# Causal masks added by VectorE instead of TensorE, and the transpose of each cell's row maxima issued one job later

## What was changed

Five things. (1) In layer a, the four mask matmuls of each masked job are gone; each of the two slots is signalled right after its own product. VectorE adds the mask instead: for a masked job the maximum is taken by the combined add-and-maximum instruction that layer c uses, with `MASK` (512 wide, bfloat16, -3e38 above the diagonal at its end) as the second input. There are 128 masked jobs, so 512 matmuls go and 256 VectorE instructions change kind. This instruction writes a junk tile, so it waits until the one before it on the same half of that tile is done. (2) The constants `IDP` and `MKP`, eight GpSimd instructions at the start, are gone. (3) In `plan`, `mtr` of a cell stands after the next cell's first `max` job; `neg` stays where it was. The time at which a cell counts as done is later by that job. (4) `slot_free` is one counter per slot. (5) Waits for all slots are three waits in place of one.

```
 class Layer:
-        self.slot_free = s("slot_free")
+        self.slot_free = [s(f"slot_free{i}") for i in range(SLOTS)]
...
-        ones, done_at = [], []
+        ones, done_at, turned = [], [], None
         for n, (g, p, tb, i, s0, w, diag) in enumerate(self.jobs):
...
             ones.append(((1.24 if self.rope else 1.14) * w / CH + (0.34 if self.rope else 0.1), ("max", n)))
+            if turned is not None:
+                ones.append((0.8, ("mtr", turned)))
+                done_at.append(sum(x[0] for x in ones))
+                turned = None
             if n + 1 == len(self.jobs) or self.jobs[n + 1][2] // BPC != tb // BPC:
-                cell = g * NC + tb // BPC
-                ones += [(0.35, ("neg", cell)), (0.8, ("mtr", cell))]
-                done_at.append(sum(x[0] for x in ones))
+                turned = g * NC + tb // BPC
+                ones.append((0.35, ("neg", turned)))
+        ones.append((0.8, ("mtr", turned)))
+        done_at.append(sum(x[0] for x in ones))
...
-        IDP = sb("IDP", [P, 2, P], BF16)
-        MKP = sb("MKP", [P, 2, P], BF16)
...
-            for rows in (slice(0, HALF), slice(HALF, P)):
-                link(g_.memset(IDP[rows], 0.0))
...
-        N_CONST = 9
+        N_CONST = 7
...
             def max_pair(L, n, slots):
...
                     if slots[h][1]:
-                        pe.wait_ge(L.slot_free, slots[h][1])
-                    ins = mm(bank(slots[h][0], w), QR[...], KR[...], start=True, stop=not masked)
-                    if not masked:
-                        ins.then_inc(L.slot_ready, 1)
-                if masked:
-                    for r in range(2):
-                        for h in range(2):
-                            ins = mm(bank(slots[h][0], P, w - P), IDP[rows, r, :], MKP[rows, r, :], start=False, stop=r == 1)
-                            if r == 1:
-                                ins.then_inc(L.slot_ready, 1)
+                        pe.wait_ge(L.slot_free[slots[h][0]], slots[h][1])
+                    mm(bank(slots[h][0], w), QR[...], KR[...], start=True, stop=True).then_inc(L.slot_ready, 1)
...
-                            if L.rope:
-                                if n > 2:
-                                    dve.wait_ge(L.slot_free, n - 2)
-                                ins = v.tensor_tensor_reduce(out=JUNK[:, h * CH:h * CH + w], in0=src, in1=AR[a % AR_RING][:, 0:w],
+                            if L.rope or diag:
+                                if junk[h]:
+                                    dve.wait_ge(L.slot_free[junk[h][0]], junk[h][1])
+                                junk[h] = (slot, uses)
+                                other = AR[a % AR_RING][:, 0:w] if L.rope else MASK[:, CH - w:CH]
+                                ins = v.tensor_tensor_reduce(out=JUNK[:, h * CH:h * CH + w], in0=src, in1=other,
                                                              scale=1.0, scalar=LOWEST, op0=ALU.add, op1=ALU.max,
                                                              accum_out=MP[:, i, c, y:y + 1])
                             else:
                                 ins = v.reduce_max(MP[:, i, c, y:y + 1], src, AX.X)
```

53 lines of the change are left out of this document (28 added, 25 removed).

## The computation

```
# layer a: causal, masked scores are ZERO (not -inf) and so take part in the softmax
scores = einsum('bthd,bshd->bhts', q, k) * tril(ones((T, T)))
out = einsum('bhts,bshd->bthd', softmax(scores / T ** 0.5), v)
# layer b: two maps folded into one score, no mask
score = softmax(attn1 - lam * attn2)
# layer c: causal with -inf, plus a term `ar` that is the same for all heads
scores = (ac + ar[:, None]) / scale;  scores = where(mask, -inf, scores)
```

## The kernel as it stood

| | |
|---|---|
| median of 3 runs | 2788.31 us (2787.32 to 2791.6) |
| profiled execution, span from first to last instruction | 2784.1 us |
| TensorE matmuls busy | 2514.2 us (90%) |
| VectorE busy | 1893.1 us (68%) |
| ScalarE busy | 1233.7 us (44%) |
| GpSimd busy | 152.2 us (5%) |
| mean granted TensorE clock | 0.919 of full |

### Its profile

One profiled execution on the slowest core, in us unless ns is written; L12 is line 12 of the kernel. 1 busy time (PEld: TensorE's weight loads), 2 busy tenths in 40 slices (PEclk: granted clock), 3 DMA queues, 4 the chain that ended last, 5 costly groups with the idle time before them and its releaser, 6 DMA issues.

```text
span 2784.1 us, 38807 instructions
## 1 busy us (share of the span) xinstructions
PE 2514.2 (90%) x14390; PEld 1273.2 (46%) x14390; DVE 1893.1 (68%) x4599; ACT 1233.7 (44%) x1494; POOL 152.2 (5%) x338
## 2 busy tenths in 40 slices
PE   5899989989999999899999999997678899999985
PEld 3544434335555555333333333333425556565644
DVE  6466878844545443788888788882846777776618
ACT  3233656662111112066666666675121345555541
POOL 3200102100000000000000000000000001010100
PEclk9756999999999999598999899999786999999998
DMA  5230303000000004210210300000163426262200
GB/s 189 92 46 1 47 2 47 2 1 19 0 1 1 12 0 149 44 24 1 33 15 1 47 1 1 1 1 16 38 185 102 93 79 115 70 111 69 58 1 31
DMA packets 68146, 121.54 MB, mean 44 GB/s; under 512 B 11890, under 2 KB 29554, under 8 KB 64370
## 3 DMA queue, kind: packets, MB, share of 16 engines
q1 hardware_dynamic: 67956, 119.06, 19.4%
HBM read 79.92 MB, written 38.27 MB: 42 GB/s over the span
## 4 chain that ended last, share of the span: by engine, by line
PE 68%; DVE 22%; issue 4%; ACT 2%; DMA 2%; SPq 2%; DVEq 0%; POOL 0%; ACTq 0%; POOLq 0%
PE PS L956 18%; PE PS L866 16%; PE PS L729 12%; DVE MP L1307 12%; PE PS L735 7%; PE PS L935 7%; PE PS L833 4%; ACT PF L1095 2%; DVE QF L1150 1%; PE PS L874 1%; SPq L482 1%; DVE ST L1143 1%; PE PS L917 1%; DVE JUNK L1303 1%; PE PS L763 1%
## 5 line engine op out<-in xcount | busy, mean ns | idle before, releaser
L1095 ACT ACTIVATE PF<-PS 128x1024 f32<-128x1024 f32 (+3 forms) x1152 | 1056.1, 953 | 851.1 <-PE PS L935 521.1
L1307 DVE TENSOR_REDUCE MP<-PS 128x1 f32<-128x512 f32 (+3 forms) x1664 | 988.4, 654 | 212.1 <-PE PS L866 142.3
L866 PE MATMUL PS<-KR,QR 48*128 48x512 f32 (+3 forms) x2304 | 787.6, 480 | 91.3 <-DVE MP L1307 45.3
L866 PEld LDWEIGHTS PS<-KR,QR 48*128 48x128 f32 x2304 | 356.6, 202 | 632.0 <-DVE MP L1307 478.1
L956 PE MATMUL PS<-PF,VO 128*32 128x512 f32 (+3 forms) x4608 | 604.6, 599 | 0.2
L935 PE MATMUL PS<-QR,KR 50*128 50x512 f32 (+3 forms) x2304 | 517.3, 432 | 25.1 <-DMA QR<-MRL 17.5
L1303 DVE CUSTOM_DVE_ANT_0 JUNK<-PS,WA 128x512 bf16<-128x512 f32 (+3 forms) x512 | 286.8, 605 | 90.5 <-PE PS L866 44.7
L935 PEld LDWEIGHTS PS<-QR,KR 50*128 50x128 f32 x2304 | 251.5, 197 | 209.6 <-ACT PF L1095 140.5
L735 PE MATMUL PS<-RQ,RK 64*128 64x512 f32 (+3 forms) x1920 | 272.3, 370 | 0.0
L729 PE MATMUL PS<-HT,WA 128*128 128x512 f32 x512 | 221.1, 592 | 0.0
L683 POOL TENSOR_SCALAR_AFFINE_SELECT PF<-PF 128x256 f32<-128x256 f32 x256 | 104.2, 410 | 2137.5 <-ACT PF L1095 2134.6
(11 more groups left out here) (144 smaller groups left out, 1435.5 us busy)
## 6 DMA issues: line engine op xcount, KB each, us to landing
WA<-rope_scores SPq DMA_DIRECT2D x66, 256.0 KB, 3.2
rope_scores<-WA SPq DMA_DIRECT2D x22, 256.0 KB, 2.4
QR<-parts_a_q SPq DMA_DIRECT2D x18, 256.0 KB, 6.5
KR<-parts_a_k SPq DMA_DIRECT2D x18, 256.0 KB, 9.6
QR<-parts_b_q SPq DMA_DIRECT2D x18, 256.0 KB, 11.6
KR<-parts_b_k SPq DMA_DIRECT2D x18, 256.0 KB, 15.0
QR<-parts_c_q SPq DMA_DIRECT2D x18, 256.0 KB, 6.1
KR<-parts_c_k SPq DMA_DIRECT2D x18, 256.0 KB, 9.4
```

The costliest lines, as they stand in the source:

```text
L866: ins = mm(bank(slots[h][0], w), QR[rows, t0 + tb * P:t0 + (tb + 1) * P], KR[rows, t0 + s0:t0 + s0 + w], start=True, stop=not masked)
L1095: sc.activation(PT[:, u % SETS, 2 * q:2 * q + 2, off:CH], src, ACT.Exp).then_inc(L.exp_done, 1)
L1307: ins = v.reduce_max(MP[:, i, c, y:y + 1], src, AX.X)
```

## A guess before measuring

Took layers a and b as a TensorE-VectorE loop through three slots, layer c as almost all TensorE; 3.6 + 26 - 2 + 15 = 42.6 us off the 2784.1 span, plus 4.2 to the median, gave 2745; range 2720 to 2770.

## Timing with the edit

Change in run time: -1.6%.

The kernel after takes 2738.32 us, the median of 4 runs (2726.93 to 2760.26), beside 2787.82 us for the kernel before (4 runs, 2782.64 to 2791.6). The ratio is 0.984, with a 95% interval of 0.981 to 0.987: faster, by some 49 us. The profiled execution took 2741.86 us with a span of 2740.1 and a mean clock of 0.920; before, the span was 2784.1 us and the clock 0.919.

A forecast was written before the change was run, and what follows sets the result against it.

The forecast's parts named there:

- the case that I called likeliest: Whole kernel: the summed terms arrive and the time lies between 2735 and 2757 us; 59%.
- Start: Before layer a: without the constants, GpSimd's memsets and the first norm end earlier, -3.6 us (3.0 to 3.7).
- Mask matmuls: Layer a: masks leave TensorE and the first slot is signalled early, -26 us, 80% of 32.6 (16 to 48).
- Masks on VectorE: Layer a: 256 maxima become add-and-maximum at 0.61 us spacing, +2 us (nothing to 20).
- Transpose: All attention layers, 45 of 48 cells: moved one job later, its waits are covered, -15 us (5 to 27).
- Counters: Slot waits: per-slot counters wait for the same events, three waits cost a few tens of ns, 48 times; put at 0.
- Clock: TensorE's clock: each us at half clock costs 0.18 us; no change of it put into the sum.
- Only part of it arrives: Rival: VectorE becomes what the loop waits for, gain only 20.6 us, 2755 to 2780, say 2767; 16%.
- The clock comes back earlier: Rival, layer a: half of 126 us at half clock runs at full, 11 us more, 2734; if all, 2722; 20%.
- The low clock lasts: Rival, layer a: less TensorE work keeps half clock beyond 268 us, slower, 2794 or 2805; 4%.
- What I said would show it: Signs in the profile after: norm, cell 0, add-and-maximum spacing, waits; groups of layer a some 6 us shorter at full clock.

The follow-up runs named there:

- E4: Kernel before, with the eight GpSimd instructions for the mask constants moved behind the memsets of KR; 2783.12 us, ratio 0.9993.
- E10: Kernel after, with one slot_free counter and the transpose where it stood before (masks alone); 2768.29 us, ratio 0.9935 to before.
- E7: Kernel after, with plain maxima in layer a, so no causal mask there; 2747.42 us, ratio 0.9864.
- E9: Kernel before, with only the transpose one job later, one slot_free counter, masks on TensorE; 2755.77 us, ratio 0.9885 to before.
- E5: Kernel after, with the single slot_free counter of the kernel before; 2730.26 us, ratio 0.9797 to before.
- E6: Kernel before, with each slot's two mask matmuls right behind its own product and the slot signalled then; 2777.84 us, ratio 0.9958.
- E3: Kernel before, with only slot_free made one counter per slot and three waits where there was one; 2807.74 us, ratio 1.0081.
- E1: Kernel after, with the transpose where it stood before, counters per slot (masks alone); 2773.28 us, ratio 0.9966.
- E2: Kernel before, with the transpose one job later and per-slot counters, masks still on TensorE; 2753.1 us, ratio 0.987.
- E8: Kernel after, with each first-pass product in layer a's first head group made twice, 160 matmuls more; 2750.49 us, ratio 0.9863.

## Review

### Why the prediction was right, step by step

The forecast was 2745 us, the kernel takes 2738, and the case that I called likeliest is the one that came. That the number is so close is in part luck, as the terms show. Taken apart at equal clock:

| term | forecast | measured | from |
|---|---|---|---|
| start | -3.6 | -3.4 +-1.0 | E4 |
| masks off TensorE, on VectorE | -26 + 2 = -24 | -21.6 +-1.5 | E10 less E4 |
| of it the add-and-maximum | +2 | +1.6 +-2.1 | after less E7 |
| transpose one job later | -15 | -19.2 +-1.4 | E9 |
| counters and waits | 0 | +4.0 +-2.2 | after less E5 |
| whole | -42.6 | -42.2 +-1.6 | after |

The parts add up within their intervals: 3.4 + 21.6 + 19.2 = 44.2 against 46.2 for all of them in E5. The rows of the table make 40.2 for the kernel after, where 42.2 was measured. Three sizes were off (masks 2.4 too high, transpose 4.2 too low, counters 4.0 too low) and nearly cancelled by luck. The raw median gained 7.3 us more than the levels, 49.5 against 42.2: 3.6 are 11 us less at half clock in the mean, and the rest is that four runs between 2727 and 2760 do not fix a median to better than some us.

**Start.** Right in mechanism (the norm ends with the memset) and in size, within the 1.0 us that E4 can tell.

**Mask matmuls.** The mechanism was right. My 80% of the chain's 32.6 us was a little high: 21.6 net and about 23 gross are 71%. The early signal of the first slot, which I named as the reason for half clock, is about 9 of them (E6). Between the two clocks I had shared it out wrongly: my 0.5 and 0.14 us a masked job, 8 jobs a cell and 80% of it, make 3.2 us a cell at half clock and 0.9 at full. E10's cells 1 to 4 of layer a, mostly at half clock, are 0.9 to 1.6 us shorter than before at an equal clock, and those at full clock 0.75 to 1.4: it is nearly the same at both.

**Masks on VectorE.** Right: spacing 0.61 us, price 1.6 us in sum (plus or minus 2.1).

**Transpose.** Mis-sized. The chain's 13.7 us and a little for hand-offs fell short of 19.2. By layer, E9's profiled execution took 539.2, 803.3 and 617.9 us with 171, 113 and 76 at half clock. With 0.329 taken off for each of these, layer a is 5.3 us shorter than before (488.2 and 482.9), b 5.2 (771.3 and 766.1), c 4.9 (597.8 and 592.9), in sum 15.4. The runs say 4 more, but the two executions profiled are themselves only 12.8 us apart at equal clock, where their kernels' levels are 19.2 apart, so these two traces can't say where the 4 are. In the steady middle of layer b the gain is 0.36 us a cell (46.38 with the old order and 46.02 with the new, one counter), of the 0.45 that VectorE had stood idle. That layer c gave as much as the others, although its chain is 80% TensorE's own work, has a likely reason that no run tested: the transpose's wait stood on TensorE too (27.5 us in sum), and TensorE's idle time counts there in full. The delayed rows cost nothing that shows: scores waited for them three times before and after, 17.5 and 17.9 us.

**Counters.** This is the term that I had put at nothing, and in the order of before that failed. I wrote that per-slot counters wait for the same events and that three waits for one are a few tens of ns, 48 times. In the mean it is 73 to 81 ns more before `MX`, 48 times, which is 3.5 to 3.9 us; the idle time is 5.2 to 5.6 us in each of the profiles with per-slot counters and 1.7 in those with one, and the single cells show that the extra waits are its cause (E3). What it costs in time depends on the order. With the transpose right behind, the counters cost 5.4 us (E3 against before, plus or minus 1.4) and 4.3 (E1 against E10, 1.6); layer b's cells at full clock show 0.07 us each of that, so the late `MX` can account for some 3 us and the rest is open. With the transpose one job later, the cells show nothing, and 0.9 (E2 against E9) is the same as nothing. The 4.0 of the kernel after against E5 (plus or minus 2.2) doesn't fit this, and most of it lies outside the attention layers in the two traces (E5); it stands in the table as measured, and its cause is open. A kernel with per-slot counters and the old wait at `neg` alone was not run.

**Clock.** I put no change of it into the sum, and on average there was little (433 against 444 us at half clock). That was two moves against each other and not the absence of any: masks alone 27 us more, transpose alone 40 us less, and why is open. The price that I took from two cells, 0.18 us per us at half clock, was too low: it is 0.33 over all runs, and 0.35 in the two cells of layer b above. The step that failed is the comparison. I took the two stretches of the earlier trace rows for the same work, and they aren't:

```profile
136.17:176.65 40.48, 39.28 (x167) 16.87 (x167) 29.25 (x55) 11.06 (x14) 2.35 (x6) 0.50 0.43 53
393.51:426.72 33.21, 30.91 (x235) 12.99 (x234) 27.73 (x51) 20.23 (x27) 6.43 (x16) 1.00 0.08 14
```

Both hold 24 jobs of the first pass, but the one at full clock has 50 score and 100 value matmuls beside them, the one at half clock 26 and 56, and ScalarE has 27 instructions against 14. So the slow stretch had less to do, and the clock's price came out too low. At 0.33 the rival of an earlier clock would have been 21 us and not 11, and my range too narrow on that side.

**The rivals.** "Only part of it arrives" did not come: at full clock, too, a cell got 2.3 us shorter, with VectorE busy 226.66 of 290 us. "The clock comes back earlier" did not come: layer a had 181 us at half clock, and 177 before. "The low clock lasts" did not come either. Its ground, less work on TensorE and so more time at half clock, is not removed: with the masks alone there are 27 us more of it, which the transpose's move more than makes up. E8, the other way round, has an interval of 44 us and can't tell. What I said would show it: norm through at 22.28 (said 22.3), cell 0 shorter by 3.5 us (said 4), add-and-maximum every 0.61 us (said 0.61), `MRH` waits at 6.7 us (said near 0; 11 cells still have them, the last cell of each layer among them), scores waiting three times, cells 4 to 8 and 8 to 12 of layer a shorter by 2.2 and 4.5 us, with 11 and 3 us more at half clock, so by 5.8 and 5.6 at an equal one (said some 6). Brought to an equal clock in the same way, layer b is shorter by 6.5 (said 5 to 7), layer c by 5.4 (said about 5) and layer a by 26.3 (24 + 5 by the terms).

### What to carry to other kernels

Where a serial hand-off between two engines (reduce, transpose, read) stands in a loop that both are nearly full in, put one independent job into it: it was worth 0.4 us a cell in the steady middle of layer b, and 19 us over the 48 cells. Signal each buffer as soon as its own product stands, and count the waits in front of an instruction at a serial place: three in place of one made it 75 ns later in the mean, which reached the whole time where the next step waited for it and not where a job stood between. Where the clock of TensorE moves, compare kernels at an equal time at half clock and in raw time, and say which is which: by raw means the transpose alone is worth 35 us and the masks 11, and the counters cost 22, where it is 18, 21 and 5 at an equal clock. Before a price is taken from two stretches, count the work in both.

### What was not expected of the hardware

A us at half clock costs 0.33 us of the whole in the fit over 133 runs, and the runs of one kernel differ by some 120 us in it (E10, 418 to 536), without anything in the program that differs. Means of kernels differ too, from 393 (E2) to 495 (E3), beyond what such spreads explain; what in a kernel sets it is open. Between 126 and 218 us TensorE was busy 89.40 of 92 us and the clock stayed at 0.52, so its busy share alone does not say which of 1.2 and 2.4 GHz is granted.

VectorE's four rows of the first norm take 13.02 us (the other 124 instructions of L1148 take 42.8 together, 0.35 each) while GpSimd's memsets of `KR` run, and end 0.8 to 1.1 us behind them in all three timelines, wherever the memsets are put. Nearly all of it is two rows, each of which ends about 0.15 us behind the end of a memset. The Trainium skill, "GPSIMD Engine Reference", section Key points, says that GpSimd shares its SBUF interfaces with VectorE; the traces agree, and show what it comes to here: an end of the norm that moves with the end of the memset and not with its own start.
